# Filler products on TensorE ahead of the first scores of three attention layers

**Trace summary.** How to read it: one execution, slowest core, us unless ns; L and a number is a source line. 1 busy time by engine, 2 the same in 40 slices (tenths; PEclk the granted TensorE clock), 3 DMA queues, 4 the chain that set the end, 5 groups by cost and what they waited for, 6 DMA issues and landing times. The chain is left out here.

```text
span 3054.9 us, 42184 instructions
## 1 busy us (share of the span) xinstructions
PE 2615.4 (86%) x13598; PEld 1404.2 (46%) x13598; DVE 1914.1 (63%) x4613; ACT 1737.0 (57%) x2858; POOL 1011.6 (33%) x1215
## 2 busy tenths in 40 slices
PE   7899978949999984777799899999768888888887
PEld 4233348913333332334233458888524444444552
DVE  6777660057787875225788620111689999999953
ACT  3566521146676773121477533332369999999953
POOL 4100020043232331121200040000568888888840
PEclk9899988969999997788799999999969999999998
DMA  5211147734443444992222268997420000100011
GB/s 172 59 49 54 46 175 218 240 91 101 100 97 93 101 97 141 401 422 103 83 61 67 64 239 251 345 336 267 136 73 22 18 22 22 29 22 20 17 32 45
DMA packets 272380, 376.18 MB, mean 123 GB/s; under 512 B 125472, under 2 KB 214432, under 8 KB 248992
## 3 DMA queue, kind: packets, MB, share of 16 engines
q1 hardware_dynamic: 256928, 348.30, 36.3%
q0 software_dynamic: 4608, 12.59, 1.3%
q10 hardware_dynamic: 10624, 12.58, 1.2%
HBM read 273.71 MB, written 49.15 MB: 106 GB/s over the span
## 5 line engine op out<-in xcount | busy, mean ns | idle before, releaser
L3241 DVE TENSOR_TENSOR_SCAN L3x_behind<-L3x_first_exp,L3x_beside_scan 128x513 f32<-128x513 f32 x256 | 309.3, 1208 | 0.0
L3121 POOL TENSOR_TENSOR L3x_fade<-L3x_behind,L3x_apart 128x1024 f32<-128x1024 f32 x128 | 280.8, 2194 | 71.2 <-DVE L3x_behind L3241 47.6
L1380 POOL COPY L1x_probs_T<-L1x_probs_blocks 32x512 f32<-32x512 f32 x256 | 156.7, 612 | 355.0 <-DVE L1x_probs_blocks L1463 343.2
L1394 ACT ACTIVATE L1x_probs<-L1x_scores,L1x_neg_max 128x512 f32<-128x512 f32 x256 | 173.4, 683 | 135.0 <-DVE L1x_neg_max L1450 134.4
L3159 ACT ACTIVATE L3x_first_exp<-L3x_scores,L3x_nm 128x512 f32<-128x512 f32 x256 | 227.4, 888 | 9.8 <-DVE L3x_nm L3233 9.7
L3187 ACT ACTIVATE L3x_probs_T<-L3x_probs_tp 128x512 f32<-128x512 f32 x256 | 203.4, 795 | 13.1 <-PE L3x_probs_tp L3049 12.9
L813 DVE CUSTOM_DVE_ANT_0 L0x_masked_scores<-L0x_s,L0x_mask_q 128x512 f32<-128x512 f32 x256 | 167.0, 685 | 61.2 <-issue 54.5
L1714 ACT ACTIVATE L2f_hiddenT<-L2f_hidden_ps,L2f_b1s 128x128 f32<-128x128 f32 x312 | 97.5, 363 | 187.3 <-PE L2f_hidden_ps L1664 187.1
L3167 ACT ACTIVATE L3x_fade<-L3x_fade,L3x_rl 128x512 f32<-128x512 f32 x256 | 198.6, 940 | 0.0
L1450 DVE TENSOR_REDUCE L1x_neg_max<-L1x_scores 128x2 f32<-128x1024 f32 x128 | 155.7, 1217 | 62.9 <-PE L1x_scores L1301 62.7
L808 DVE TENSOR_REDUCE L2x_neg_max<-L2x_s 128x1 f32<-128x512 f32 x256 | 164.6, 685 | 44.8 <-PE L2x_s L704 44.5
(11 more groups left out here) (540 smaller groups left out, 6082.2 us busy)
## 6 DMA issues: line engine op xcount, KB each, us to landing
L1x_probs_T<-L1x_probs_blocks SPq DMA_DIRECT2D x768, 64.0 KB, 2.0
L2f_w1s<-in_L_w SPq DMA_DIRECT2D x39, 1024.0 KB, 5.8
L2f_w2s<-in_L_w SPq DMA_DIRECT2D x39, 1024.0 KB, 7.3
L1f_w1s<-in_L_w SPq DMA_DIRECT2D x32, 1024.0 KB, 18.0
L1f_w2s<-in_L_w SPq DMA_DIRECT2D x32, 1024.0 KB, 13.1
L0f_w1s<-in_L_w SPq DMA_DIRECT2D x16, 1024.0 KB, 5.5
L0f_w2s<-in_L_w SPq DMA_DIRECT2D x16, 1024.0 KB, 7.2
L0x_q_stack<-L0x_q_parts SPq DMA_DIRECT2D x96, 64.0 KB, 2.6
```

Of the source, the lines that this page charges most:

```text
L1394: nc.scalar.activation(p[:, n % 3, h, :], s[:, n % 2, h, :], ACT.Exp, bias=nmax[:, n % 4, h:h + 1], accum_out=den[:, n % 4, h:h + 1]).then ...
L3121: nc.gpsimd.tensor_tensor(fz[:, f:f + 2, :], bs[:, fb:fb + 2, 0:S], w, ALU.mult).then_inc(y_done, 1)
L3241: nc.vector.tensor_tensor_scan(bs[:, f, :], ex[:, t, :], beside[:, 0:1].to_broadcast([P, S + 1]), 0.0, ALU.add, ALU.bypass).then_inc(f_don ...
```

**Timings so far.**

| what | before |
|---|---|
| median of the timed runs | 3047.24 us |
| the profiled execution's own time | 3056.67 us |
| its span | 3054.9 us |
| mean granted TensorE clock | 0.927 |
| TensorE matmuls, busy | 2615.4 us (86%) |
| VectorE, busy | 1914.1 us (63%) |
| ScalarE, busy | 1737.0 us (57%) |
| L2 row maximum of one tile, VectorE, mean | 685 ns |

**Task.**

```python
query = split_heads(q @ wq.T + bq)      # q = layernorm(x)
key_h = split_heads(k @ wk.T + bk)      # k = v = ctx_1024
value = split_heads(v @ wv.T + bv)
scores = jnp.einsum('bhqd,bhkd->bhqk', query, key_h) * scale
scores = jnp.where(mask == 0, -1e9, scores)
attn = softmax(scores)
x = x + (einsum('bhqk,bhkd->bhqd', attn, value) -> (B, S, D)) @ wo.T + bo
```

**Change tried.** After the last query projection (and, where there is one, the last rotation or sum of values) TensorE waits until all projections are read out, and then multiplies the identity by 512 columns of the normalised x in fp32, 13 times in L0, 30 times in L2 and 20 times in L3. The results go to a projection accumulator that nobody reads any more.

```diff
+KEEP_BUSY = {"L0x_": 13, "L2x_": 30, "L3x_": 20}
...
                 if rope:
                     rotate(NJ - 1)
                 if masked:
                     value_sums(2)
+                pe.wait_ge(acc_read, NJ)
+                for i in range(KEEP_BUSY[tag]):
+                    nc.tensor.matmul(acc[:, 0, :], c.ident[:], c.xnT[:, 0, 0:512], start=True, stop=True)
```

**Estimate beforehand.** Fillers ahead of the block's end were taken to delay every engine: 10.6 + 3.9 + 7.1 = 21.6 us, about +25 with half-clock filler, about 3 returned: +22 us. Predicted 3069 us, between 3051 and 3078.

**After the run.** Run time went up by 0.57%.

The changed kernel takes 3067.85 us, the median of three runs (3066.31 to 3069.0), against 3047.24 us before. The ratio is 1.0057 with a 95% interval of 1.0039 to 1.0075: 12 to 23 us slower.

A forecast was written before the change was run, and what follows sets the result against it.

The forecast's parts named there:

- The price of a product: In the filler: one fp32 product of 512 columns costs about 0.86 us at full clock; 30 products are 25.7 us.
- L2's overrun: Before L2's first scores: 30 products take 25.7 us against a gap of 15.1, delaying every engine by 10.6 us.
- The clock under the filler in L0 and L3: Clock already at 0.50 when L0's filler begins, costing 1 to 2 us more, and in L3 as much.
- The L3 term: L3's filler: 20 products take 17.1 us against a gap of 10.0, overrun 7.1 us, plus 1 to 2 at half clock.
- The clock falls again in the first heads: First two heads: VectorE's maxima (685 ns a tile) leave TensorE mostly idle, so the clock falls again in most layers.
- What comes back: Gain from the raised clock over the layers: about 3 us is left once the clock falls again.
- The sum of +22 us: Whole kernel: about +25 us of overrun and half-clock filler, with about 3 us of gain left.
- What a full clock is worth: Pipelined work at half rate after the gaps: some 11 to 13 us in L2, 4 or 5 in L0, 1 or 2 in L3.

**Why the prediction was right, and where its terms were off.**

The prediction was 3069 us, the time is 3067.85 us, slower as forecast (12 to 23 us by the interval). The main cause is the length of the filler. The engines meet between the projections and the attention, TensorE reached this meeting last, and everything behind it started late: the attention block's first matmuls came 5.2, 11.0 and 6.1 us later in L0, L2 and L3, 22.3 us in all, measured from each layer's first query projection. That it is the length and nothing else in the change, two runs show: with 6, 17 and 11 products in place of 13, 30 and 20 the kernel took 3048.5 us beside 3048.6 us for the kernel before, and with the 30 products of L2 alone 3060.8 us.

- **The price of a product.** Forecast as 0.86 us, from four instructions in 1.88 us. Right: the 30 products took 25.91 us. They fill a gap of 15.09 us, and L2's overrun was forecast as 10.6 us and measured as 11.0.
- **The clock under the filler in L0 and L3.** Forecast as half for the first products, for 1 to 2 us more in each. In L0 this held: 13 products took 12.58 us in place of 11.1. In L3 it failed: its 20 products ran at a clock of 1.00 throughout and took 17.38 us. The clock had not fallen in that run before they began, so that the value sums ahead of them were faster, too. That is not certain: with 11 products in L3 in place of 20, the first of them did run at half clock, and the 11 took 10.17 us. The L3 term, an overrun of 7.1 us and 1 to 2 more, measured 6.1.
- **The clock falls again in the first heads.** Forecast because VectorE's maxima at 685 ns a tile pace scores that need 0.21 us each. Right in all three layers: it was at 0.50 again 3 us after the first score in L0, about 4 us after it in L2, and about 5 us after the first matmul of the block in L3. For L0 and L2 the reason is shown: with 6, 17 and 11 products and ten small ones between and behind the scores of the first two heads, the clock stayed at 1.00, and the kernel took 3044.6 us. Two more small products in each of heads 0 to 3 gained nothing (3045.6 us). For L3 the reason was not tried.
- **What comes back.** Forecast as about 3 us, measured as 3.8: the attention blocks start 22.3 us late and the three layers are 18.5 us longer. One layer differed by up to 1.6 us between profiled executions with no filler in it, so the 3.8 us are rough. The sum of +22 us was met by +20.6 us between the medians, since the errors were small and partly cancelled; with an interval of 12 to 23 us, so close a match is in part luck.
- **What a full clock is worth.** Forecast as 11 to 13 us in L2 and 4 or 5 in L0, from half the matmuls in a window at half clock. This was off by a factor of two: with small products between the first scores that held the clock at 1.00, the way from the first score to the first value product shortened by 6.1 us in L2 and 2.2 us in L0. In L2 at half clock a head took 4.04 us and VectorE waited for scores; at full clock it took 2.93 us, VectorE worked almost without idle time (busy 11.62 of 12 us, 1480 to 1492 us) and TensorE's weight loads waited for it. The forecast compared the matmuls in two windows with different work, 12 in 4 us at half clock and 25 at full: the window at full clock already held value products, eight short instructions in 1.06 us. The total didn't suffer, because the clock fell and this term was hardly used; that is luck as far as this term goes. A forecast for a kernel that does hold the clock would have been too low by some 8 us.

The Trainium skill, in TensorE: Matmul & The Clock Gate, section Part 1: The HAM clock gate (the "warmup" mystery), says that the half rate is the resting state and that activity lifts it. The traces here agree in part. The clock goes between 1.00 and 0.50 (2.4 and 1.2 GHz), and in L0 it came back 2 to 3 us after the filler began. But in L2 of the kernel before, TensorE was busy 16.00 of 16.00 us from 1484 to 1500 us and the clock stayed at 0.50; there the measurement decides. The Trainium skill, in section Terms of the same page, puts the penalty of a throttled stretch at its length times (1 - K/N), half of it at half clock. For L2 before, at 0.50 from the first score at 1477.2 us to about 1506 us, that would be some 14 us, an estimate by that page; holding the clock at 1.00 brought 6.1 us there, and the measurement decides.

**What to carry to other kernels.**

Work that only keeps TensorE busy must end before the moment at which the other engines would be ready; count it by the pitch of the same instruction in the trace, here 0.86 us for one fp32 product of 512 columns. It also has to bridge what follows: here the first heads started at another engine's pace (VectorE's in L0 and L2), and the clock fell again 3 to 5 us into them though it began at 1.00. And the worth of a full clock is what the next engine leaves of it: work out what VectorE and ScalarE need for one round of the slow stretch before doubling TensorE's rate.

**What the runs showed of the hardware.**

A stream without a gap at half clock didn't bring the clock back in L2 before: TensorE is busy 16.00 of 16.00 us from 1484 to 1500 us, at 0.50 throughout. It rose at about 1506 us (1504 to 1508 us: 0.76), when the first value products had begun at 1504.3 us; in the kernel with 6, 17 and 11 products it rose at about 1493.3 us, after some 14 us of such work and ahead of the first value product at 1497.5 us. In L0 before, whose first heads also add products of the mask with all 128 rows, the clock rose about 5 us after the work without gaps began. What tells these apart was not tried. The view of windows of the kernel before, in L2:

```profile
1484.00:1500.00 16.00, 16.00 (x48) 5.02 (x49) 10.08 (x21) 11.19 (x13) 0.00 (x0) 0.50 0.00 0
```

VectorE is busy 10.08 and ScalarE 11.19 of these 16 us (1.28 of them a table load that comes once), so a faster TensorE could not have doubled the pace. The pace of a head improved by 4.04 / 2.93 = 1.38, and 2.93 us is what VectorE needs for a head when it doesn't wait.
